# Second layer: normalisation on GpSimd, intermediate x by channel, another order of transfers and engine work

## The edit

The first layer's store writes `x1_scratch` as 192 channels by pixels, and the loads of the second layer read it so: three transfers for a pair of residual rows where there were four. The normalisation of the second layer moves from ScalarE and VectorE to GpSimd, which does it after the scaling of the attention; VectorE copies each image's two factors into a small tile first. The third pair of heads comes first in the units, in the scaling, in the spreads and in the transposes; the halves of `y[1]` are joined after unit 3, and the spread of that pair for the second half of the image is made ahead of the image's first copies. SyncE's order of stores and loads is changed, with the residual load of the third and fourth pair of rows ahead of the store before it.

```diff
             def store(i, slot):
                 for c in range(NC):
                     past(sp, res_done[c], NWIN * (i + 1))
-                sp.dma_start(x1[bass.ds(i, 1), :, :].rearrange("a p n -> (a p) n"),
-                             x[:, slot * NWIN:(slot + 1) * NWIN, :, :].rearrange("p a c n -> p (a c n)")) \
-                    .then_inc(x_stored, 16)
+                sp.dma_start(x1[bass.ds(i, 1), :, :].rearrange("a (c p) (r n) -> p (a r) c n", c=NC, n=ROW),
+                             x[:, slot * NWIN:(slot + 1) * NWIN, :, :]).then_inc(x_stored, 16)
                 sp.wait_ge(x_stored, 16 * (i + 1))
...
-        UNITS = [((0, 0), (1, 0)), ((0, 2), (1, 2)), ((2, 0), (2, 2)),
-                 ((0, 1), (1, 1)), ((0, 3), (1, 3)), ((2, 1), (2, 3))]
+        UNITS = [((2, 0), (2, 2)), ((0, 0), (1, 0)), ((0, 2), (1, 2)),
+                 ((2, 1), (2, 3)), ((0, 1), (1, 1)), ((0, 3), (1, 3))]
+        PAIRS_IN_TURN = [2, 0, 1]
...
-        def affine(i, c):
-            return norm[:, 0, bass.ds(i, 1), c], norm[:, 1, bass.ds(i, 1), c]
-
...
+        def dve_affine(dve, i):
+
+            at(dve, xn_raw, NORMS * i)
+            dve.sem_inc(passed, 1)
+            dve.tensor_copy(affine[:, :, :], norm[:, :, bass.ds(i, 1), :].rearrange("p k a c -> p k (a c)")) \
+                .then_inc(affine_ready, 1)
+
+        def pool_norm(pool, i, n):
+            pool.wait_ge(x_loaded[n % NC], 32 * (NORMS // NC * i + n // NC + 1))
             if n == 0:
-                at(eng, v_raw, 2 * V_BANKS * i)
-                at(eng, pooled_ready, 2 * NC * i)
...
+                at(pool, v_raw, 2 * V_BANKS * i)
+                at(pool, pooled_ready, 2 * NC * i)
+                pool.wait_ge(affine_ready, i + 1)
+            pool.sem_inc(passed, 1)
             c, first = n % NC, 2 * WIN * (n // NC) + SHIFT
-            dst = xn[:, c, 0, first:first + 2 * WIN, 1:4]
-            dve.tensor_scalar(dst, rows[:, c, NWIN - 1, :, 4:WIN], scale, shift, ALU.mult, ALU.add).then_inc(xn_raw, 1)
+            for dst, src in (norm_piece(n, 0, 0, QS, SHIFT + 1, SHIFT + 1 + WIN, 0, WIN),
+                             norm_piece(n, 1, 0, QS, 11, XQ, 0, 5),
+                             norm_piece(n, 1, 1, QS, 0, 4, 3, WIN),
+                             (xn[:, c, 0, first:first + 2 * WIN, 1:4], rows[:, c, NWIN - 1, :, 4:WIN])):
+                piece = pool.tensor_scalar(dst, src, affine[:, 0, c:c + 1], affine[:, 1, c:c + 1], ALU.mult, ALU.add)
+            piece.then_inc(xn_raw, 1)
...
+            turn = PAIRS_IN_TURN.index(hp)
+            unit = 2 * NHP * i + NHP * g + turn
+            act.wait_ge(a_ready, NHP * i + turn + 1)
...
-            at(dve, o_raw, NU * UB * i + NU // 2 * UB * g - (UB if hp < 2 else 0))
+            at(dve, o_raw, NU * UB * i + NU // 2 * UB * g - (2 * UB if hp == 2 else 0))
...
-            pe.wait_ge(t_ready, KINDS * NHP * (2 * i + g) + (KINDS * NHP if u % 3 == 2 else 2 * KINDS))
+            pe.wait_ge(t_ready, KINDS * NHP * (2 * i + g) + (KINDS if u % 3 == 0 else KINDS * NHP))
...
             def load_for_norm(i, n):
-                at(sp, xn_act, NORMS * i + n - 1)
-                sp.sem_inc(passed, 1)
                 at(sp, xn_raw, NORMS * i + n - 1)
                 sp.sem_inc(passed, 1)
                 if n == 0:
                     at(sp, a_raw, JP * i)
                     sp.sem_inc(passed, 1)
+                c, first = n % NC, 2 * (n // NC)
                 for k in range(2):
-                    sp.dma_start(rows[:, n % NC, :, WIN * k:WIN * (k + 1), :].rearrange("p w r n -> p w (r n)"),
-                                 pair_rows(x1, i, 0, CH, n // NC, n % NC, k, k + 1)
-                                 .rearrange("p k (w n) -> p (k w) n", w=NWIN)).then_inc(x_loaded[n % NC], 16)
-
-            def pieces(dram, i, pr):
-                s = pr % 2
-                return ((rb[0:CH, s, 0:3:2, :], pair_rows(dram, i, 0, CH, pr, 0)),
-                        (rb[CH:128, s, 0:3:2, :], pair_rows(dram, i, 0, 32, pr, 1)),
-                        (rb[0:64, s, 1:2, :], pair_rows(dram, i, 32, CH, pr, 1, 0, 1)),
-                        (rb[64:128, s, 1:2, :], pair_rows(dram, i, 32, CH, pr, 1, 1, 2)))
+                    sp.dma_start(rows[:, c, :, WIN * k:WIN * (k + 1), :].rearrange("p w r n -> p w (r n)"),
+                                 x1[bass.ds(i, 1), CH * c:CH * (c + 1), (first + k) * ROW:(first + k + 1) * ROW]
+                                 .rearrange("a p (w n) -> (a p) w n", w=NWIN)).then_inc(x_loaded[c], 16)
 
             def load_for_residual(i, pr, front=False):
                 if front:
...
                     sp.sem_inc(passed, 1)
                 past(sp, out_stored[pr % 2], 64 * (2 * i + pr // 2))
                 sp.sem_inc(passed, 1)
-                for chip, dram in pieces(x1, i, pr):
+                s = pr % 2
+                two = x1[bass.ds(i, 1), :, 2 * pr * ROW:2 * (pr + 1) * ROW].rearrange("a p (k n) -> (a p) k n", k=2)
+                for chip, dram in ((rb[:, s, 0:3:2, :], two[0:128, :, :]),
+                                   (rb[0:64, s, 1, :], two[128:C, 0, :]),
+                                   (rb[64:128, s, 1, :], two[128:C, 1, :])):
                     sp.dma_start(chip, dram).then_inc(res_loaded[pr % 2], 16)
...
-                for pr in range(4):
-                    if norms and pr < 3:
-                        load_for_norm(i + 2, 2 * pr + 2)
-                        load_for_norm(i + 2, 2 * pr + 3)
-                    store(i, pr)
-                    if 0 < pr < 3:
-                        load_for_residual(i, pr + 1)
+                if norms:
+                    load_for_norm(i + 2, 2)
+                    load_for_norm(i + 2, 3)
+                store(i, 0)
+                if norms:
+                    load_for_norm(i + 2, 4)
+                load_for_residual(i, 2)
+                if norms:
+                    load_for_norm(i + 2, 5)
+                store(i, 1)
+                if norms:
+                    load_for_norm(i + 2, 6)
+                load_for_residual(i, 3)
+                if norms:
+                    load_for_norm(i + 2, 7)
+                store(i, 2)
+                store(i, 3)
...
             def image(i, front, norms):
...
                 pool_wait_unit(pool, i, 0)
-                pool_save(pool, 0, NM, 0)
+                pool_save(pool, 1, NM, 3)
                 if front:
                     pool_pool(pool, i + 1, 1, 0)
                 pool_wait_unit(pool, i, 1)
-                pool_save(pool, 0, 2 * NM, 1)
-                pool_save(pool, 0, 3 * NM, 2)
+                pool_save(pool, 0, NM, 0)
                 if front:
                     pool_pool(pool, i + 1, 1, 1)
                 pool_wait_unit(pool, i, 2)
-                pool_save(pool, 1, NM, 3)
+                pool_save(pool, 0, 2 * NM, 1)
+                pool_save(pool, 0, 3 * NM, 2)
                 pool_wait_unit(pool, i, 3)
+                pool_add(pool, i, 1, NM, 3)
+                pool.wait_ge(yfix, YFIX * i + 5)
+                pool.sem_inc(passed, 1)
+                pool_join_halves(pool, i)
+                pool.wait_ge(yfix, YFIX * i + 9)
+                pool.sem_inc(passed, 1)
+                pool_wait_unit(pool, i, 4)
                 pool_add(pool, i, 0, NM, 0)
                 pool_add(pool, i, 0, 2 * NM, 1)
-                pool_wait_unit(pool, i, 4)
+                if front:
+                    pool_scale(pool, i + 1, 2)
+                pool_wait_unit(pool, i, 5)
                 pool_add(pool, i, 0, 3 * NM, 2)
+                pool_wrap_y(pool, i)
                 if front:
                     pool_scale(pool, i + 1, 0)
-                pool_wait_unit(pool, i, 5)
-                pool_add(pool, i, 1, NM, 3)
-                pool.wait_ge(yfix, YFIX * i + 8)
-                pool.sem_inc(passed, 1)
-                pool_join_halves(pool, i)
-                pool_wrap_y(pool, i)
-                if front:
-                    for hp in range(1, NHP):
-                        pool_scale(pool, i + 1, hp)
+                    pool_scale(pool, i + 1, 1)
+                if norms:
+                    for n in range(NORMS):
+                        pool_norm(pool, i + 2, n)
...
                 add(i, 0)
+                turn(i, 1, 2)
                 add(i, 1)
+                add(i, 2)
                 turn(i, 1, 0)
-                add(i, 2)
-                turn(i, 1, 1)
                 if front:
-                    for jp in range(4):
+                    for jp in range(2):
                         dve_centre(dve, i + 1, jp)
-                turn(i, 1, 2)
+                for n, k in enumerate(ORDER):
+                    dve_turn(dve, i, 1, 1, k)
+                    if front:
+                        dve_centre(dve, i + 1, 2 + n)
                 if front:
-                    for jp in range(4, JP):
+                    for jp in range(5, JP):
                         dve_centre(dve, i + 1, jp)
```

(106 more changed lines are left out.)

25 lines of the change are left out of this document (2 added, 23 removed).

## What the kernel has to compute

```python
x = x + window_attention(_gn(x))   # 7x7 windows, shifted by 3, 6 heads of 32
x = x + outlook(_gn(x))

def _gn(v, G=32, eps=1e-5):        # 6 channels a group, over the whole image
    g = v.reshape(B, H, W, G, C // G)
    m, s = mean(g, (1, 2, 4)), var(g, (1, 2, 4))
    return ((g - m) / sqrt(s + eps)).reshape(v.shape)

def outlook(x):                    # K = 3, stride 2, h = w = 28
    v = x @ Wv
    patches = 3x3 patches of pad(v) at stride 2         # B, h*w, 9, 6, 32
    pooled = x.reshape(B, h, 2, w, 2, C).mean((2, 4))
    a = softmax((pooled @ Wa + ba).reshape(B, h*w, 6, 9, 9) * 32**-0.5)
    out = einsum('bnhpq,bnqhd->bnphd', a, patches)
    y = scatter-add of out's 9 positions into pad(image), pad removed
    return y @ Wp + bp
```

## Baseline

| | |
|---|---|
| time, median of three runs (us) | 8056.32 (8051.8 to 8064.5) |
| the profiled execution: time, span (us) | 8046.75, 8045.0 |
| granted TensorE clock, mean | 0.914 |
| busy (us): PE, DVE, ACT, POOL | 6743.1, 5371.1, 4419.6, 1382.2 |
| 988 us of the second layer, 5088 to 6076: PE, DVE, ACT, POOL busy (us) | 704.47, 530.24, 551.29, 202.94 |
| granted clock there | 0.83 |

### Its profile

The page is one execution under the profiler, slowest core; times in us unless marked ns, Lnnn a source line. Parts: engine busy times, 40 slices in busy tenths (PEclk is TensorE's granted clock), DMA queues, the critical chain, the costliest instruction groups (busy, mean ns, idle before and its releaser), DMA issues. The chain is left out here.

```text
span 8045.0 us, 187660 instructions
## 1 busy us (share of the span) xinstructions
PE 6743.1 (84%) x67716; PEld 5170.3 (64%) x67716; DVE 5371.1 (67%) x8662; ACT 4419.6 (55%) x11427; POOL 1382.2 (17%) x1487
## 2 busy tenths in 40 slices
PE   7999999999999999999966776777777777776776
PEld 5777777777777777777755565565565565565565
DVE  6878788887878888787865555555555555555554
ACT  4555555555555555555536555556555555555554
POOL 1111111111111111111112122122121121121221
PEclk9999999999999999999987888888888888888888
DMA  1110101111010111101012222222322322322322
GB/s 41 36 48 24 48 24 48 36 36 48 24 48 24 48 38 34 48 24 48 24 40 50 61 59 65 62 59 65 71 50 65 73 48 65 74 50 61 74 54 69
DMA packets 525880, 394.37 MB, mean 49 GB/s; under 512 B 419794, under 2 KB 519027, under 8 KB 519220
## 3 DMA queue, kind: packets, MB, share of 16 engines
q1 hardware_dynamic: 525364, 387.26, 19.5%
HBM read 233.02 MB, written 154.14 MB: 48 GB/s over the span
## 5 line engine op out<-in xcount | busy, mean ns | idle before, releaser
L951 DVE STREAM_TRANSPOSE t<-z 128x1536 f32<-128x1536 f32 x576 | 1000.5, 1763 | 599.4 <-ACT z L931 599.3
L1007 PE MATMUL l_bank<-t,vbd 128*64 128x144 f32 (+2 forms) x12288 | 922.3, 319 | 522.5 <-DVE rb L1101 467.0
L931 ACT ACTIVATE z<-a 32x126 f32<-32x126 f32 (+1 forms) x4608 | 1205.2, 293 | 277.9 <-DVE t L951 108.3
L1007 PEld LDWEIGHTS l_bank<-t,vbd 128*64 128x64 f32 x12288 | 873.5, 160 | 589.0 <-DVE rb L1101 462.6
L358 POOL TENSOR_TENSOR prob<-prob,rtotal 128x1176 f32<-128x1176 f32 x256 | 559.5, 2186 | 3569.0 <-DVE rtotal L353 3569.0
L240 PE MATMUL l_bank<-xn,wqkv 96*128 96x392 f32 (+1 forms) x3072 | 1080.1, 498 | 45.7 <-ACT q L251 42.1
L970 PE MATMUL l_bank<-wv,xn 96*64 96x96 f32 x14336 | 813.5, 288 | 352.2 <-ACT vbd L984 329.7
L970 PEld LDWEIGHTS l_bank<-wv,xn 96*64 96x64 f32 x14336 | 785.4, 168 | 373.9 <-ACT vbd L984 350.8
L240 PEld LDWEIGHTS l_bank<-xn,wqkv 96*128 96x128 f32 (+1 forms) x3072 | 569.7, 189 | 533.4 <-ACT q L251 62.2
L274 PE MATMUL l_bank<-wqkv,xn 96*128 96x192 f32 (+1 forms) x4096 | 782.2, 332 | 0.0
L392 ACT ACTIVATE pt<-l_bank 128x384 f32<-128x384 f32 x1024 | 474.7, 489 | 525.1 <-PE l_bank L367 524.9
(11 more groups left out here) (106 smaller groups left out, 9777.9 us busy)
## 6 DMA issues: line engine op xcount, KB each, us to landing
x<-in_x SPq DMA_DIRECT2D x32, 2352.0 KB, 13.0
x_scratch<-x SPq DMA_DIRECT2D x32, 2352.0 KB, 10.6
pooled<-x_scratch SPq DMA_DIRECT2D x512, 147.0 KB, 3.2
rb<-x_scratch SPq DMA_DIRECT2D x128, 294.0 KB, 3.4
rb<-x_scratch SPq DMA_DIRECT2D x384, 98.0 KB, 3.1
out<-rb SPq DMA_DIRECT2D x128, 294.0 KB, 3.2
out<-rb SPq DMA_DIRECT2D x384, 98.0 KB, 2.8
wqkv<-in_w_qkv SPq DMA_DIRECT2D x1, 436.5 KB
```

Source lines behind the costliest of these rows:

```text
L931: act.activation(diagonal, src[:, qy, p0:p1, :, :], ACT.Copy).then_inc(signal, 1)
L951: dve.transpose(t[:, hp, REGION[k]:REGION[k] + NCOL * 32].rearrange("p (y x l b) -> p x y b l", y=K, l=32, b=2), z[:, k, :].rearrange("p ( ...
L1007: mm = pe.matmul(OB[k % 6][64 * tile:64 * tile + 64, slot * NCOL:(slot + nk) * NCOL], vbd[:, V_TILES * (q % 2) + NM * (q // 2) + m, hp, :] ...
```

## A guess before measuring

TensorE was taken to wait on hand-overs, not work at its limit. Residual wait from 15 to about 5 us and value wait down 1 to 2, times 31, gave about 355 us: 7,710 us predicted, range 7,560 to 7,900.

## On the chip

The edit saved 9.1% of the run time.

| | before | after |
|---|---|---|
| time, median (us) | 8054.06 (8046.48 to 8064.5) | 7325.93 (7317.18 to 7327.26) |
| ratio, 95% interval | | 0.9093 [0.9077, 0.9109] |
| span of the profiled execution (us) | 8045.0 | 7323.4 |
| granted TensorE clock, mean | 0.914 | 0.956 |

The account below looks back on a forecast made before the run.

Parts of the forecast that it names:

- The bound: TensorE, where the change acts, waits on hand-overs: about 15 us an image for residual additions ahead of unit 0.
- the path to it: Residual additions wait 76.7 us for loads queued behind norm loads; norms run late between ScalarE's and VectorE's spreads and transposes.
- Waiting more than work: ScalarE stands 133.0 us, 16 an image, before its norm pieces; after the change it no longer blocks on norm loads.
- The wait for value banks: TensorE's wait for ScalarE's emptying of the value banks, about 11 us an image, falls by 1 to 2.
- GpSimd's share: GpSimd's 32 norm pieces an image take an estimated 12 us, perhaps 20, and fit its idle time.
- the sum: Residual wait from 15 to about 5 us, value wait down 1 to 2: 11 to 12 an image, about 355 us.
- The rival on the other side: Stores and residual loads wait behind norm loads for GpSimd; pieces twice as slow give 8,150 us; chance of slower 0.10.
- The opening: The two opening norms, run on GpSimd, cost about 10 us.

## Afterwards

### Why the prediction held in direction and missed in size

Main cause of the 728 us: the norm left ScalarE and VectorE. With the norm put back alone, the changed kernel took 7967.8 us, 642 us worse. With the norm moved alone, the kernel before took 7681.1 us, 387 us better. The new order of transfers on top of that gave 171 us, and the third pair first with the engines' order about 170 to 180 us, which two kernels with x by window show. The layout of x gave nothing measurable (7330.9 us with the old layout, 7325.9 us without).

- **The bound, held; the path to it, in part.** The prediction said that TensorE, where the change acts, waits for hand-overs, above all for residual additions ahead of unit 0, which wait for loads queued behind norm loads that run late. The wait for residual additions went from 467.0 to 109.9 us in the whole run, 14.6 to 3.4 us an image; the prediction had 15 to 5. ScalarE and VectorE take instructions in program order: one ScalarE norm piece held everything behind it for 9.19 us until its load had landed, and VectorE's residual additions came 11 to 15 us apart. After, they came 7 to 8 us apart. The Trainium skill ("TensorE: Matmul & The Clock Gate", Architectural detail) calls ScalarE's and VectorE's queues strictly first in, first out; the trace agrees with this 9.19 us. The wait that the norm's move shortened was not the one for the loads: with the norm moved alone, VectorE's wait for residual loads rose from 307.2 to 365.9 us, while its wait for ScalarE's spreads fell from 599.3 to 380.1 us and TensorE's for residual additions from 467.0 to 249.3 us. The new order of transfers then cut the wait for the loads to 203.5 us. And only a part of TensorE's wait was ahead of unit 0: in the image shown below 8.79 us, with 6.04 us more ahead of unit 1.
- **Waiting more than work, held in the main.** The prediction spoke of the engines' blocking. Put into the changed kernel in the norm's old places, idle work of a little more than the norm's size, which waits for no transfer, cost 200 us (7525.4 us); the norm itself cost 642 us there.
- **The wait for value banks, mis-sized.** Predicted to fall by 1 to 2 us an image; it fell from 329.7 to 245.1 us, 2.6 us an image. Most of it came with the third pair and the engines' order: with the norm and the order of transfers alone it was still 312.4 us.
- **GpSimd's share, held.** Predicted 12 us an image, perhaps 20; it took 541.7 us in all, 16.9 us an image. GpSimd had room: after the change it is busy 26% of the span.
- **The failed step: the sum.** The prediction added up the gain from two terms, the shorter wait for residual additions and the shorter wait for value banks: "11 to 12 us an image, times 31, about 355 us". These two made 442 us (357.1 and 84.6). With 442 us the sum would have come to about 7,620 us, still inside the range. Everything else was put at nothing, and that is what failed. First, the time of the matmuls themselves: the granted clock rose from 0.83 (4200 to 7800 us before) to 0.90 (4200 to 7100 us after), and the same matmuls were busy 176.0 us less, 5.5 us an image. Second, the wait before the logits fell by 63.7 us and that before the projection by 62.7 us, together 4 us an image. The first of these came with the third pair and the engines' order (152.5 us without them), the second with the norm (4.3 us before the projection with the norm moved alone, from 65.6). Other waits before the units and the values grew by 25 us meanwhile, so that all together come to 719.5 of the 721.6 us by which the profiled execution is shorter. The chance of these terms was in the profile before: the projection's wait of 61.2 us had the same releaser as the units' wait, and the clock of 0.83 in a stretch with gaps said that part of the work ran at the lower of the clock's two levels. The range ended at 7,560 us because no term stood for either.
- **The clock follows the gaps, shown; what it is worth in the whole time, not isolated.** TensorE's timeline has the first matmuls of unit 0 and of unit 1 (start, duration, in brackets the idle time before). Before the change:

```profile
6061.52 6.56 PE L1007 MATMUL l_bank<-t,vbd 128*64 128x144 f32 x64 [8.79 <-DVE rb L1101]
...
6074.11 6.94 PE L1007 MATMUL l_bank<-t,vbd 128*64 128x144 f32 x84 [6.04 <-DVE rb L1101]
```

After the change:

```profile
5918.64 3.67 PE L1004 MATMUL l_bank<-t,vbd 128*64 128x144 f32 x64 [3.24 <-DVE rb L1098]
...
5924.20 9.16 PE L1004 MATMUL l_bank<-t,vbd 128*64 128x144 f32 x128 [1.88 <-DVE rb L1098]
```

  The clock over these stretches, in windows of 4 us (busy us of PE, PEld, DVE, ACT and POOL, the granted clock, DMA share and GB/s), before the change:

```profile
6055.00:6059.00 4.00, 0.00 (x0) 0.00 (x0) 2.67 (x2) 2.79 (x10) 0.00 (x0) 0.74 0.68 193
6059.00:6063.00 4.00, 1.49 (x12) 1.44 (x14) 3.06 (x6) 0.00 (x0) 0.00 (x0) 0.50 0.17 48
6063.00:6067.00 4.00, 4.00 (x44) 3.88 (x44) 1.22 (x5) 0.00 (x0) 0.00 (x0) 0.50 0.62 115
```

After the change, where the units of an image begin:

```profile
5916.00:5920.00 4.00, 1.36 (x26) 1.36 (x28) 1.70 (x4) 3.77 (x16) 1.25 (x4) 1.00 0.61 104
5920.00:5924.00 4.00, 2.31 (x46) 2.12 (x40) 0.48 (x1) 1.91 (x7) 1.73 (x4) 1.00 0.94 229
5924.00:5928.00 4.00, 3.80 (x56) 3.53 (x57) 4.00 (x8) 0.28 (x2) 2.93 (x6) 1.00 0.76 230
```

  Before the change unit 0 began after 8.79 us of waiting and ran at the lower level (0.50, 1.2 GHz); after it, behind a wait of 3.24 us, at the upper one (1.00, 2.4 GHz). The 64 matmuls took 6.56 us before and 3.67 us after. The Trainium skill ("TensorE: Matmul & The Clock Gate", What's actually happening) has half clock as the state of an idle array and full clock as that of a busy one; the rows of unit 0 agree. The length of the last wait alone does not decide the level: after the change the values still ran at 0.50 from 5892 to 5896 us, behind a wait of only 2.52 us. The kernel before with its gaps filled by matmuls that nobody reads had the clock at 0.89 instead of 0.83 and unit matmuls of 302 instead of 319 ns, in the same time (8069.2 us against 8067.7), as the added matmuls used up what they gave.
- **The rival on the other side, partly real.** The prediction's way to a slower kernel was that stores and residual loads still stand behind norm loads that wait for GpSimd. With the norm moved and the old order of transfers, VectorE's wait for residual loads did grow, by 58.7 us in all, but TensorE's wait for residual additions was down to 249.3 us; with the new order it was 81.3 us. The new order paid that price back, and without GpSimd's norm the rest of the change, this order in it, gave only 100 us.
- **The opening.** The prediction had 10 us for the first images' norms on GpSimd. TensorE's wait for the wrapped `xn` went from 21.0 to 25.8 us, so about 5.

### What to carry to other kernels

An instruction that waits for a transfer delays all that stands behind it in its engine's stream, here by up to 9.19 us on ScalarE, and with it what other engines wait for: move such pieces to an engine with slack before shortening anything, and then reorder the queue of transfers, which was worth 171 us more here. Where a change should close a gap, add up all waits with the same releaser, and let the matmul time shrink with the clock in stretches that show a granted clock well below 1. Parts of a change need not add up: the norm was worth 387 us alone and 642 us with the rest in place.

### What the runs showed of the hardware that was not expected

GpSimd's norm pieces, with two factors a partition, took longer than its copies would suggest. By form, from 5500 to 6484 us after the change:

```profile
L827 POOL TENSOR_SCALAR xn<-pooled,affine 96x392 f32<-96x392 f32 x84 | 57.0, 679 | 179.9 <-DMA pooled<-x_scratch 119.3 <-PE l_bank L967 60.6
...
L827 POOL TENSOR_SCALAR xn<-pooled,affine 96x280 f32<-96x280 f32 x84 | 53.6, 638 | 0.0
L827 POOL TENSOR_SCALAR xn<-pooled,affine 96x168 f32<-96x168 f32 x84 | 42.1, 501 | 0.0
...
L827 POOL TENSOR_SCALAR xn<-pooled,affine 96x42 f32<-96x42 f32 x84 | 32.6, 389 | 0.0
```

Between the largest and the smallest the difference, 290 ns for 350 elements, is 0.83 ns an element, close to the 0.85 ns between the kernel's copies of 192 and 96 elements (345 and 263 ns). At that slope the fixed part would be an estimated 354 ns (389 - 42 x 0.83), where the copies give about 180. The four forms do not lie on one line, though: 168 to 280 elements cost 137 ns more, 280 to 392 only 41 ns. The pieces also differ in the pattern of the elements that they read and write, so whether the factors or the patterns make them longer than copies was not tried. For 392 elements GpSimd's 679 ns is a little under ScalarE's 716 ns before the change. The Trainium skill ("GPSIMD Engine Reference", Engine selection) has GpSimd at roughly line rate for one input; here its 638, 501 and 389 ns stand against 421, 386 and 288 ns of VectorE for the same forms before, 1.3 to 1.5 times as long, so the trace agrees only roughly.
